# Scan over channels: rows of B and C by broadcasting DMA, part of the products on GpSimd

## What was changed

The projection to B, C and dt is made from the tokens before the sort, together with the scores; its result (64 columns per token) is sorted by the permutation matrix as a table. The sorted rows of B and C are stored to DRAM and loaded again by DMAs that broadcast each row to 128 partitions, into three buffers for B and two for C, each of one group. GpSimd multiplies by B the odd states and by C every fourth state, and makes the permutation matrix, delta and du of units 1 to 3; it also adds the prompts to the unsorted table. The number of counting products falls from 28 to 2 per unit, the wait for all units' normalisation ahead of unit 0 goes, the copy of a unit's tokens goes, and the loop over units is unrolled. Semaphores are shared with another layer to make room for the new ones.

```diff
+    pool_b = [n for n in range(states) if n % 2 == 1]
+    pool_c = [n for n in range(states) if n % 4 == 1]
+    dve_b = [n for n in range(states) if n not in pool_b]
+    dve_c = [n for n in range(states) if n not in pool_c]
...
+    def slot_free(eng, u, g):
+        if nth_group(u, g) > 2:
+            eng.wait_ge(summed, nth_group(u, g) - 2)
+
+
+    def sync(sp):
+        for u in range(UNITS):
+            sp.wait_ge(rows_ready, u + 1)
+            source = rows[u * 2 * states:(u + 1) * 2 * states]
+            sp.dma_start(source, sorted_rows[64:96]).then_inc(rows_stored, 16)
+            sp.wait_ge(rows_stored, 16 * (u + 1))
+            for g in range(groups):
+                i = u * groups + g
+                first = u * 2 * states + g * group
+                if i >= 3:
+                    last = ((i - 3) // groups, ((i - 3) % groups) * group + 1)
+                    sp.wait_ge(b_used, upto(dve_b, *last))
+                    sp.wait_ge(b_used_pool, upto(pool_b, *last))
+                sp.dma_start(b_rows[i % 3], spread(rows[first:first + group], 0, P)).then_inc(b_loaded[i % 3], 16)
+                if i >= 2:
+                    last = ((i - 2) // groups, ((i - 2) % groups) * group + 1)
+                    sp.wait_ge(c_used, upto(dve_c, *last))
+                    sp.wait_ge(c_used_pool, upto(pool_c, *last))
+                sp.dma_start(c_rows[i % 2], spread(rows[first + states:first + states + group], 0, P)).then_inc(c_loaded[i % 2], 16)
...
+    def sort_rows(pe, v):
+        pe.wait_ge(perm_ready, v + 2)
...
+                mm = nc.tensor.matmul(bank(4)[:, b * PIX:(b + 1) * PIX], table[:, tt, :], perm[:, tt, :], start=it == 0, stop=it == IT - 1)
+        mm.then_inc(rows_psum, 1)
...
-        def spread_b(n):
-            if n >= 2:
-                pe.wait_ge(b_used, u * states + (n - 1))
-            nc.tensor.matmul(b_bank(n), spread(pick[:, n], 1, P), parts[:, k.unit_of(u)], start=True, stop=True).then_inc(b_done, 1)
-
-        def spread_c(n):
-            if n >= 2:
-                pe.wait_ge(c_used, u * states + (n - 1))
-            nc.tensor.matmul(c_bank(n), spread(pick[:, states + n], 1, P), parts[:, k.unit_of(u)], start=True, stop=True).then_inc(c_done, 1)
-
...
+    def add_up(pe, u, g):
+        for n in range(g * group, (g + 1) * group):
+            if n in pool_c:
+                pe.wait_ge(c_used_pool, upto(pool_c, u, n))
+            else:
+                pe.wait_ge(c_used, upto(dve_c, u, n))
+            for ct in range(CT):
+                mm = nc.tensor.matmul(bank(ct), ident, h_all[g % 2][:, ct, n % group, :], start=False, stop=n == states - 1)
+        mm.then_inc(summed, 1)
...
-    def split_projections(dve, v):
-        dve.wait_ge(xd_psum, v + 1)
-        nc.vector.tensor_copy(xd, bank(7)[96:P, :]).then_inc(xd_ready, 1)
-        k.split(dve, parts[:, k.unit_of(v)], rest, bank(7)[0:96, :]).then_inc(parts_ready, 1)
-
-    def finish_delta(dve, v):
-        dve.wait_ge(soft_ready.sem, soft_ready(v + 1))
-        flat_delta = delta.rearrange("p t n -> p (t n)")
-        nc.vector.scalar_tensor_tensor(flat_delta, flat_delta, 0.0, z.rearrange("p t n -> p (t n)"), ALU.max, ALU.add)
-        dve.drain().then_inc(delta_ready, 1)
-
...
-    def dve_scan(dve, u, first, front):
+    def dve_scan(dve, u):
         V = nc.vector
-        V.tensor_tensor(du, delta, xs, ALU.mult)
-        dve.drain()
         for g in range(groups):
             h, d = h_all[g % 2], decay[g % 2]
-            if g >= 2 or not first:
-                dve.wait_ge(summed, u * groups + (g - 1))
+            slot_free(dve, u, g)
+            b_in(dve, u, g)
             for n in range(g * group, (g + 1) * group):
-                dve.wait_ge(b_done, u * states + (n + 1))
-                V.tensor_tensor(h[:, :, n % group, :], du, spread(b_bank(n), 1, CT), ALU.mult).then_inc(b_used, 1)
-            dve.wait_ge(decay_ready, u * groups + (g + 1))
+                if n in dve_b:
+                    V.tensor_tensor(h[:, :, n % group, :], du, spread(b_row(u, n), 1, CT), ALU.mult).then_inc(b_used, 1)
+            dve.wait_ge(decay_ready.sem, decay_ready(nth_group(u, g)))
 
             V.memset(d.rearrange("p t s (b n) -> p (t s b) n", n=PIX)[:, :, 0:1], 0.0)
             dve.drain()
+            dve.wait_ge(b_used_pool, upto(pool_b, u, g * group + 1))
             flat = h.rearrange("p t s n -> p (t s n)")
             V.tensor_tensor_scan(flat, d.rearrange("p t s n -> p (t s n)"), flat, 0.0, ALU.mult, ALU.add).then_inc(scanned, 1)
             dve.drain()
+            c_in(dve, u, g)
             for n in range(g * group, (g + 1) * group):
-                dve.wait_ge(c_done, u * states + (n + 1))
-                V.tensor_tensor(h[:, :, n % group, :], h[:, :, n % group, :], spread(c_bank(n), 1, CT), ALU.mult).then_inc(c_used, 1)
-            if g == 0 and not first:
+                if n in dve_c:
+                    V.tensor_tensor(h[:, :, n % group, :], h[:, :, n % group, :], spread(c_row(u, n), 1, CT), ALU.mult).then_inc(c_used, 1)
+            if g == 0 and u:
                 add_back(dve, u - 1)
-            if front:
-                dve_front[g](dve, u + 1)
+            if u + 1 < UNITS:
+                if g == 1:
+                    find_buckets(dve, u + 1)
+                elif g == 2:
+                    find_rank(dve, u + 1)
...
+    def add_prompts(pool, v):
+        G = nc.gpsimd
+        pool.wait_ge(own_ready, v + 1)
+        pool.wait_ge(scores_ready, 2 * v + 2)
+        if v:
+            pool.wait_ge(rows_stored, 16 * v)
+            pool.wait_ge(z_psum, v)
+        G.tensor_tensor(chosen, spread(own.rearrange("p t n -> p n t"), 3, states), spread(prompts.rearrange("p (n s) -> p n s", n=buckets), 2, TT), ALU.mult)
+        pool.drain()
+        for n in (4, 2, 1):
+            G.tensor_tensor(chosen[:, 0:n], chosen[:, 0:n], chosen[:, n:2 * n], ALU.add)
+            pool.drain()
+        c = table[:, :, 64 + states:64 + 2 * states]
+        return G.tensor_tensor(c, c, chosen[:, 0], ALU.add)
+    def pool_front(pool, v):
+        G = nc.gpsimd
+        add_prompts(pool, v)
+        pool.wait_ge(rank_ready, v + 1)
+        pool.wait_ge(permt_psum.sem, permt_psum(v))
+        for tt in range(TT):
+            G.tensor_scalar(perm[:, tt, :], k.iota, rank[:, tt:tt + 1], None, ALU.is_equal)
+        pool.drain().then_inc(perm_ready, 1)
+    def pool_delta(pool, v):
+        G = nc.gpsimd
+        pool.wait_ge(soft_ready.sem, soft_ready(v + 1))
+        pool.wait_ge(decay_ready.sem, decay_ready(nth_group(v - 1, groups - 1)))
+        G.tensor_scalar(raw, raw, 0.0, None, ALU.max)
+        pool.drain()
+        G.tensor_tensor(delta, raw, z, ALU.add).then_inc(delta_ready, 1)
+        pool.drain()
+        pool.wait_ge(b_used, upto(dve_b, v - 1, states - 1))
+        G.tensor_tensor(du, delta, xs, ALU.mult).then_inc(du_ready, 1)
+        pool.drain()
+    def gpsimd(pool):
+        G = nc.gpsimd
+        def weigh(u, g):
+            for n in range(g * group, (g + 1) * group):
+                if n in pool_b:
+                    slot_free(pool, u, g)
+                    b_in(pool, u, g)
+                    G.tensor_tensor(h_all[g % 2][:, :, n % group, :], du, spread(b_row(u, n), 1, CT), ALU.mult).then_inc(b_used_pool, 1)
+        pool.wait_ge(prep_ready.sem, prep_ready(2))
+        add_prompts(pool, 0).then_inc(perm_ready, 1)
+        pool.wait_ge(du_ready, 1)
+        for u in range(UNITS):
+            weigh(u, 0)
+            for g in range(groups):
+                if g + 1 < groups:
+                    weigh(u, g + 1)
+                elif u + 1 < UNITS:
+                    pool_delta(pool, u + 1)
+                for n in range(g * group, (g + 1) * group):
+                    if n in pool_c:
+                        pool.wait_ge(scanned, nth_group(u, g))
+                        c_in(pool, u, g)
+                        h = h_all[g % 2][:, :, n % group, :]
+                        G.tensor_tensor(h, h, spread(c_row(u, n), 1, CT), ALU.mult).then_inc(c_used_pool, 1)
+                if u + 1 < UNITS and g == 2:
+                    pool_front(pool, u + 1)
```

More of the change, by code:

```diff
@@ L1846, in layer_scan_channels @@
     groups = states // group
+    n_cols = buckets + 2 * states + 32
     scratch = Carver(k.W, 12288, 32768)
-    means_n = scratch.take(CT, buckets)
+    columns = scratch.take(CT, n_cols)
     mean_sq = scratch.take(CH, rows=buckets)
@@ L1851, in layer_scan_channels @@
     norm = scratch.take(2, rows=buckets)
-    prompts = scratch.take(P, rows=buckets)
+    prompt_rows = scratch.take(P, rows=buckets)
+    prompts = scratch.take(P)
     neg_a = scratch.take(CT, states)
@@ L1865, in layer_scan_channels @@
     xs = scratch.take(CT, UNIT)
[L1866 to L1871, removed]
+    table = scratch.take(TT, P)
+    sorted_rows = scratch.take(UNIT)
+    chosen = sorted_rows[:, 0:buckets * TT * states].rearrange("p (n t s) -> p n t s", n=buckets, t=TT)
     delta = scratch.take(CT, UNIT)
```

(202 more changed lines are left out.)

212 lines of the change are left out of this document (99 added, 113 removed).

## The computation

```python
# x: 8 images, 256 tokens, 256 channels; 8 buckets, 16 states
buckets = argmax(l2norm(x) @ l2norm(means).T)
sort_idx = argsort(buckets, stable=True)          # tokens sorted by bucket
xs = take(x, sort_idx)
prompt = (means @ prompt_weight.T)[b_sorted]
x_dbl = einsum('bdl,cd->bcl', u, x_proj_weight)   # u = xs transposed
dts, Bm, Cm = x_dbl[:, :32], x_dbl[:, 32:48], x_dbl[:, 48:] + prompt.T
delta = softplus(einsum('brl,dr->bdl', dts, dt_projs_weight) + dt_projs_bias)
def step(h, (u_t, d_t, b_t, c_t)):
    h = exp(d_t[..., None] * A) * h + (d_t * u_t)[..., None] * b_t[:, None, :]
    y = einsum('bdn,bn->bd', h, c_t)
y = scan(step) + D * u
out = take(y, inverse of sort_idx)                # added to the residual x
```

## Baseline

| what | before |
|---|---|
| median of 3 executions | 2145.47 us (2145.17 to 2146.65) |
| the profiled execution, own time | 2156.62 us |
| its span, first to last instruction | 2154.8 us |
| TensorE / weight load busy | 1646.6 / 1087.1 us |
| VectorE busy | 1030.2 us |
| ScalarE busy | 695.4 us |
| GpSimd busy | 328.1 us, 384 instructions |
| mean granted TensorE clock | 0.834 |
| scans of this layer on VectorE | 32, 141.6 us, the first at 973.1 us, the last at 1313.0 us |

### One profiled run, no edit

The page is one execution under the profiler, slowest core; times in us unless marked ns, Lnnn a source line. Parts: engine busy times, 40 slices in busy tenths (PEclk is TensorE's granted clock), DMA queues, the critical chain, the costliest instruction groups (busy, mean ns, idle before and its releaser), DMA issues.

```text
span 2154.8 us, 22401 instructions
## 1 busy us (share of the span) xinstructions
PE 1646.6 (76%) x6418; PEld 1087.1 (50%) x6419; DVE 1030.2 (48%) x1962; ACT 695.4 (32%) x1208; POOL 328.1 (15%) x384
## 2 busy tenths in 40 slices
PE   5877548999995877757787767499559965775894
PEld 2555445766772545333344334266537752364782
DVE  3233352222224555328998996554453343345552
ACT  2233322333333454323334342232313223022441
POOL 0000002222211000000000000165024410003660
PEclk8877559999996899967888888699579987876997
DMA  8000051110002000300000002322611130202223
GB/s 279 1 0 0 0 195 32 35 34 34 30 24 81 0 0 1 117 0 1 0 0 0 0 0 108 109 88 76 238 35 64 64 107 9 44 3 87 88 82 127
DMA packets 82021, 118.25 MB, mean 55 GB/s; under 512 B 21613, under 2 KB 69422, under 8 KB 80814
## 3 DMA queue, kind: packets, MB, share of 16 engines
q1 hardware_dynamic: 64654, 73.84, 10.2%
q0 software_dynamic: 15744, 43.01, 6.1%
q10 hardware_dynamic: 1568, 0.71, 0.1%
HBM read 82.89 MB, written 34.64 MB: 55 GB/s over the span
## 4 chain that ended last, share of the span: by engine, by line
PE 60%; DVE 20%; ACT 7%; DVEq 4%; issue 4%; DMA 3%; SPq 1%; ACTq 1%; POOL 0%; POOLq 0%
PE PS L842 13%; PE PS L863 11%; DVE W L2107 6%; PE PS L851 4%; PE PS L463 3%; DVE W L2101 3%; PE PS L838 3%; PE PS L203 2%; PE PS L504 2%; PE PS L792 2%; PE PS L1300 2%; DVEq L2105 2%; PE PS L861 2%; PE PS L824 2%; DMA W<-rows_y 2%
## 5 line engine op out<-in xcount | busy, mean ns | idle before, releaser
L755 POOL DMA_INDIRECT S<-rows_x,SOURCE x164 | 158.9, 969 | 1325.7 <-DVE SOURCE L1028 1257.8
L842 PE MATMUL PS<-W,S 128*128 x624 | 294.0, 604 | 6.4 <-DVE S L1033 3.6
L863 PE MATMUL PS<-W,S 128*128 x1092 | 255.0, 380 | 0.5 <-DVE S L1058 0.4
L1033 DVE COPY S<-PS 128x256 f32<-128x256 f32 x164 | 69.6, 424 | 316.4 <-PE PS L824 316.4
L759 POOL DMA_INDIRECT rows_y<-S,TARGET x164 | 161.2, 983 | 379.9 <-DVE S L1056 226.8
L863 PEld LDWEIGHTS PS<-W,S 128*128 128x128 f32 x1092 | 198.6, 190 | 23.3 <-issue 1.1
L842 PEld LDWEIGHTS PS<-W,S 128*128 128x128 f32 x624 | 119.8, 193 | 110.7 <-issue 105.2
L1987 PE MATMUL PS<-W,WS 128*128 128x512 f32 x256 | 150.4, 742 | 8.7 <-DVE W L2111 8.7
L1136 ACT ACTIVATE S<-PS 128x512 f32<-128x512 f32 (+1 forms) x125 | 66.3, 530 | 280.6 <-PE PS L842 197.1
L2107 DVE TENSOR_TENSOR_SCAN W<-W 128x2048 f32<-128x2048 f32 x32 | 141.6, 4424 | 2.4
L1132 ACT ACTIVATE S<-PS,WS 128x128 f32<-128x128 f32 x312 | 84.7, 382 | 86.3 <-PE PS L851 86.0
(11 more groups left out here) (416 smaller groups left out, 2524.2 us busy)
## 6 DMA issues: line engine op xcount, KB each, us to landing
W<-in_w SPq DMA_DIRECT2D x2, 8192.0 KB, 25.5
W<-rows_y SPq DMA_DIRECT2D x32, 512.0 KB, 7.4
W<-in_w SPq DMA_DIRECT2D x4, 4096.0 KB, 12.9
rows_x<-S SPq DMA_DIRECT2D x16, 512.0 KB, 6.6
W<-in_w SPq DMA_DIRECT2D x2, 2048.0 KB, 19.2
S<-rows_x,SOURCE POOLq DMA_INDIRECT x164, 2.7
rows_y<-S,TARGET POOLq DMA_INDIRECT x164, 2.4
gram<-W SPq DMA_DIRECT2D x16, 162.0 KB, 2.0
```

Of the source, the lines that this page charges most:

```text
L755: pool.indirect_dma_start(xc[j % DEPTH], None, k.dram["rows_x"], bass.IndirectOffsetOnAxis(k.SOURCE[:, j:j + 1], 0)).then_inc(xc_loaded[j ...
L842: mm = nc.tensor.matmul(up_bank(s)[:, b * 512:(b + 1) * 512], xct[:, ct, :], w1[:, ct, bass.ds(e, 1), b * 512:(b + 1) * 512], start=ct == ...
L863: mm = nc.tensor.matmul(out[:, 0:CH], ht[s][:, f, :], w2[:, bass.ds(e, 1), f, :], start=f == 0, stop=f == inner - 1)
```

## Timing with the edit

Change in run time: +1.0%.

| | before | after |
|---|---|---|
| median | 2145.49 us (2145.17 to 2146.65, 4 runs) | 2166.87 us (2164.72 to 2171.27, 4 runs) |
| span of the profiled execution | 2154.8 us | 2165.8 us |
| VectorE / GpSimd busy, whole program | 1030.2 / 328.1 us | 1043.5 / 570.6 us |
| the layer: its first VectorE instruction to its last addition to X | 890.8 to 1329.5: 438.7 us | 881.1 to 1340.2: 459.1 us |
| of it, up to the first scan | 82.3 us | 63.3 us |

The ratio after to before is 1.0101, 95% interval 1.0084 to 1.0119: the kernel became 1% slower. The profiled execution of before reached this layer 9.7 us later than that of after, and its own time (2156.62 us) lies 11 us above its median. So the length of the layer is the fair comparison: 438.7 to 459.1, 20.4 us more, beside 21.4 us between the medians.

What follows compares the result with a forecast made beforehand. VectorE was taken to set the pace, busy 81.11 of 87.00 us per unit. 2145 - 76 (VectorE work) - 15 (head) = 2054 us, plus 36 for engines disturbing each other: 2090 us, range 2045 to 2182.

Steps and rivals of the forecast that it cites:

- Work taken from VectorE: Per unit on VectorE: 19 us less, from 87.00 to 68, with waits at their present size; 76 over four units.
- the terms named for it (14.6, 2.4 and at least 3 us): VectorE, per unit: 12 products 14.6 us, delta and du 2.4 us, permutation and split some 3 us at least.
- The head: Between count and first scan: 15 of 39.4 us gone, by fewer counting products and a short sort of the rows.
- GpSimd's own price: On GpSimd, per product: assumed to take as long as two of VectorE's products; no row shows one.
- the 35 us forecast for all of GpSimd's work: On GpSimd, per unit: its 12 products, du, delta and permutation come to some 35 us.
- The step that failed: GpSimd beside VectorE, SBUF operands: if they disturb each other a fourth of GpSimd's time, 9 us per unit return, 36 in all.
- the waits were taken to keep their size: VectorE, per unit: the estimate of 68 us assumes the waits at their present size.
- The rival named ahead of the run: GpSimd and two-SBUF-operand VectorE instructions never overlap: 99 us per unit, +48 over four, less 15, about 2178 us; four in ten.

## Looking back

### Why the prediction was wrong

The change moved 12 of 32 products per unit from VectorE to GpSimd, and let both engines read the rows of B and C in SBUF instead of PSUM. The kernel got slower, 2145.5 to 2166.9 us, where 2090 was forecast and a gain given 56 chances in 100.

**Main cause.** A GpSimd instruction that reads SBUF and a VectorE instruction with two SBUF operands did not run together: each waited for the other's end. This made the kernel slower; with all else equal it cost 46.5 us. In the kernel after, VectorE's products by C took a mean of 2.45 us and those by B 1.99 us, where both took 1.22 us before, and its scans 4.80 us instead of 4.42; against 1.21 us a product and 4.42 us a scan this stretch is 95.1 us. GpSimd needs 1.99 to 2.35 us for a product that takes VectorE 1.21, so a product handed over costs more than it saves wherever the two cannot overlap. Three measurements show it. With two waits of the new order removed (VectorE waiting for the bucket count and for the unit before's result), the kernel took 2120.4 us with every product on VectorE and 2166.8 us with 12 of a unit's 32 on GpSimd. With GpSimd only writing, for nearly the same time and with the same signals (one execution), the layer fell by 62.0 us and VectorE's products lay at 1.22 us beside it. With VectorE's second operand in PSUM (one execution) its products took 1.22 us while GpSimd multiplied, and only its scans were held up, to a mean of 5.26 us; the layer was 48.5 us shorter. The Trainium skill (SBUF — State Buffer, "Who interferes with whom") states that a VectorE instruction with two SBUF inputs contends with a GpSimd instruction that reads SBUF, not with one that only writes it, and that one with at most one SBUF input, outside the 2-port performance modes, does not. The traces agree in all three cases: VectorE products beside GpSimd's took about 3.1, 1.22 and 1.22 us. They also show that the scan, which has two SBUF inputs, is held in the same way.

**Work taken from VectorE** was forecast as 19 us per unit. From the first scan to the end of the last, the group rows have 47 products fewer, 55.2 us at the 1.17 us of busy time that one took there before, and VectorE's other work fell by 24.5 us, to 8.2. Together that is 79.7 us, or 19.9 per unit. This step was right, though the terms named for it (14.6, 2.4 and at least 3 us) add up to 20 and not 19.

**The head** was forecast 15 us shorter, and became 19.0 us shorter. Right, and a little small.

**GpSimd's own price** was assumed as two of VectorE's products, 2.4 us. Undisturbed ones take 1.99 to 2.35 us. Right. Eight products by B at 2.35 us and four by C at 1.99 make 26.8 us per unit, close to the 28.8 us in the 35 us forecast for all of GpSimd's work, which left out the prompts. In the trace GpSimd was busy 235.2 us among the scans, 59 per unit, because the time in which it was held counts as busy. The Trainium skill (GPSIMD Engine Reference, "Elementwise — side-by-side cycle accounting") gives 4497 ns for a tensor_tensor addition of 2048 fp32 elements, by which 1024 would be an estimated 2.25 us; the traces' 1.99 and 2.35 us lie on either side of it.

**The step that failed** was that the engines disturb each other "for a fourth of that time, 9 us per unit". The disturbance was full exclusion: the stretch alone is 95.1 us in all, or 24 per unit, where 36 in all was forecast. VectorE's idle time among the scans rose by another 21.5 us, where the waits were taken to keep their size. The fourth had no row behind it. With the busy times of the groups between the first and the last scan, the layer's sum is -55.2 (products moved) - 24.5 (split, copies, permutation, delta, du) + 95.7 (stretch, by this count) + 21.5 (idle) - 19.0 (head) + 1.9 (end) = +20.4 us, the length by which it grew. The rival named ahead of the run, full exclusion with 2178 us, was the mechanism that happened. Its time was too high because it had the scans 48 us longer, where they became 37.5 us longer, and the head 15 us shorter, where it became 19.0.

**The waits** of the new order (for the bucket count and for the result of the unit before) are a second cost, but hidden under the first. With the products still on GpSimd, moving the bucket count removed a wait of 20.2 us and the layer kept its length (459.1 to 459.3 us): VectorE then waited 18.9 us for GpSimd's product and 18.8 us for ScalarE's decays. With the products back on VectorE alone the kernel took 2151.9 us; removing the waits at the count (16.7 us) and at the addition to X (15.2 us) as well brought it to 2120.4 us, 1.3% below the kernel before. So the rest of the change, the early projection, the broadcast rows, the shorter head and the small work that stays on GpSimd, is worth about 25 us together once its order is mended; no run tells these parts from each other.

### What to carry to other kernels

Before work goes from VectorE to GpSimd, look where VectorE's operands lie. If VectorE sets the pace and its instructions have both in SBUF, the times of the two engines add, and a product that GpSimd takes must be cheaper there than on VectorE to gain anything; here it was dearer by 0.8 us or more. Operands in PSUM on VectorE's side, as in the kernel before, are what lets GpSimd run beside its products, if not beside its scans, and a change that moves them to SBUF so that GpSimd can read them gives that away. What a kernel with the right rows in PSUM and products on GpSimd would take is not shown: the run with PSUM operands left out the making of those rows there. The Trainium skill (Perfetto Trace Analysis, "Optimizing Scalar/DVE Operations") says in the same sense that offloading between these two might not help; this case puts 46.5 us on 48 products. In a trace, a mean that has risen while the shortest of its group has not is a sign of such a collision, to be confirmed by laying the two timelines over each other. Removing a wait is worth its length only where nothing else holds the same engine. With products on GpSimd, removing 20.2 us of wait gave nothing; with all products on VectorE, removing two waits of 31.9 us gave 31.6 between the medians, 27.0 in the layer.

### What the runs showed of the hardware

- A VectorE scan with both operands in SBUF is held like a product: 6.40 us instead of 4.42 at worst in the kernel after. It stands in the profile as one long instruction and not as a wait.
- GpSimd fills 128 x 1024 f32 in 0.95 us and multiplies it in 1.99 to 2.35 us undisturbed; next to scans a product took up to 6.55 us.
- The broadcasts of 512 KB to 128 partitions landed in 4.1 and 4.9 us (medians), and no wait of VectorE or GpSimd for them shows among the scans: there, the rows by way of DRAM cost no wait.
- TensorE had less to do and a lower granted clock: 0.84 among the scans before, 0.76 after. That the one brought the other is not shown. The last eight sums of the layer took 3.71 us before, at a granted clock of 1.00 (2.4 GHz), and 5.38 us after, at 0.68, between its two levels of 1.2 and 2.4 GHz. This is most of the 1.9 us at the layer's end:

```profile
1318.75:1322.46 3.71, 3.70 (x8) 1.43 (x8) 1.07 (x1) 0.00 (x0) 0.00 (x0) 1.00 0.00 0
```

```profile
1327.70:1333.08 5.38, 5.37 (x8) 2.08 (x8) 1.08 (x1) 0.00 (x0) 0.00 (x0) 0.68 0.00 0
```

The first row is the window of those sums in the kernel before, the second that in the kernel after. Ahead of them TensorE was busy 260.35 of 344.40 us among the scans before, and 226.92 of 381.91 after.
